# A graph-network edge loop: new instruction order on every engine, and the splitting into high and low parts moved between GpSimd, ScalarE and VectorE

### What does this kernel compute?

```python
edge_feat = jnp.concatenate([x[src], x[dst], edge_attr], axis=-1)   # x: layer-normalised nodes
h = mish(edge_feat @ W1 + b1)            # mish(x) = x * tanh(softplus(x))
messages = mish(h @ W2 + b2)
agg = jax.ops.segment_sum(messages, dst, num_segments=x.shape[0])
```

### Which lines change?

The edge loop's streams of all five engines are rewritten. What they compute stays the same.

- Attributes: they are loaded twice side by side by two DMAs, transposed unsplit, and split after the transpose: ScalarE's copy rounds all 128 rows, then VectorE overwrites rows 64 to 127 with the remainder. GpSimd's cast and subtraction go.
- The remainder of the messages, `msg_lo`, is computed half (tile 1 of the pair) by GpSimd, half (tile 0) by VectorE.
- The order in each stream is new; ScalarE's and VectorE's last operations on a pair's message lie one step later than before, the gather from the second table is issued one step later, and TensorE takes the transposes of gathered rows in two parts and the low-part matmuls of the second layer one step later.

The diff, cut to its core (first ScalarE, then VectorE, GpSimd, SyncE and TensorE):

```diff
-                if second:
-                    act.wait_ge(S["ln2"], g + 1)
-                    nc.scalar.activation(a2, a2, ACT.Exp, scale=-1.0).then_inc(S["quot2"], 1)
+                if exists(f):
+                    act.wait_ge(S["ln2"], f + 1)
+                    nc.scalar.activation(a3, a3, ACT.Exp, scale=-1.0).then_inc(S["quot2"], 1)
...
-                    nc.scalar.activation(eaT[:, n % 2, :], ps_1[:, n % 2, 0, :], ACT.Copy).then_inc(S["eaT_ready"], 1)
+                    nc.scalar.activation(eaT[:, n % 2, :], ps_1[:, n % 2, 0, :], ACT.Copy).then_inc(S["eaT_hi"], 1)
...
+            for s in range(FIRST, LAST + 1):
+                p, r, g, f, m, n, l = s, s - 1, s - 2, s - 3, s - 4, s + 1, s + 2
+                a1, h, a2, a3 = act1[:, p % 2], act1[:, r % 2], act2[:, g % A2], act2[:, f % A2]
...
+                if exists(m):
+                    add_sums(m, 0)
+                if exists(f):
+                    if f >= 2:
+                        dve.wait_ge(S["sum_ps"], f - 1)
+                    dve.wait_ge(S["msg_ready"], f + 1)
+                    nc.vector.tensor_copy(msg_hi[:, f % 2], a3).then_inc(S["msg_hi_ready"], 1)
+                if exists(g):
+                    dve.wait_ge(S["exp2"], g + 1)
+                    nc.vector.tensor_scalar(a2, a2, EXP_MAX, 1.0, ALU.min, ALU.add).then_inc(S["inc2"], 1)
+                if exists(r):
+                    dve.wait_ge(S["h_hi"], r + 1)
+                    nc.vector.tensor_tensor(hTl[:, r % 2], h, f32(hTh[:, r % 2]), ALU.subtract).then_inc(S["h_lo"], 1)
+                if exists(n):
+                    dve.wait_ge(S["eaT_hi"], n + 1)
+                    nc.vector.tensor_tensor(eaT[EDIM:, n % 2, :], ps_1[EDIM:, n % 2, 0, :], f32(eaT[EDIM:, n % 2, :]), ALU.subtract).then_inc(S["eaT_lo"], 1)
+                if exists(m):
+                    add_sums(m, 1)
+                if exists(f):
+                    dve.wait_ge(S["msg_hi_ready"], f + 1)
+                    nc.vector.tensor_tensor(msg_lo[:, f % 2, 0], a3[:, 0], f32(msg_hi[:, f % 2, 0]), ALU.subtract).then_inc(S["msg_lo0_ready"], 1)
...
-                    nc.gpsimd.tensor_copy(ea_hl[:, k, :, 0:EDIM], ea_sl[:, b % IN]).then_inc(S["ea_hi"], 1)
-                    pool.wait_ge(S["ea_hi"], b + 1)
-                    nc.gpsimd.tensor_tensor(ea_hl[:, k, :, EDIM:2 * EDIM], ea_sl[:, b % IN], f32(ea_hl[:, k, :, 0:EDIM]), ALU.subtract).then_inc(S["split"], 1)
...
-                    nc.gpsimd.tensor_tensor(msg_lo[:, m % 2], act2[:, m % 3], f32(msg_hi[:, m % 2]), ALU.subtract).then_inc(S["msg_lo_ready"], 1)
+                    nc.gpsimd.tensor_tensor(msg_lo[:, p % 2, 1], act2[:, p % A2, 1], f32(msg_hi[:, p % 2, 1]), ALU.subtract).then_inc(S["msg_lo1_ready"], 1)
...
-                        sp.dma_start(ea_sl[:, k, j, :], ea_scr[bass.ds(first, P), :]).then_inc(ea_in[k], 16)
+                        for half in range(2):
+                            sp.dma_start(ea_sl[:, k, j, half * EDIM:(half + 1) * EDIM], ea_scr[bass.ds(first, P), :]).then_inc(ea_in[k], 16)
...
+            for s in range(FIRST, LAST + 1):
+                p, n, r, g, m = s, s + 1, s - 1, s - 2, s - 4
...
+                    gathered_bank(p, 1).then_inc(S["gath_read"], 1)
...
+                    lo_tile(g, 1)
...                   # lin1 of pair p, 8 matmuls
+                    lo_tile(g, 0).then_inc(S["lin2_ps"], 1)
...                   # sums of pair m, 4 matmuls
+                    hi_tile(r, 1)
...                   # transposes of the attributes of pair n
+                    hi_tile(r, 0)
...
+                    pe.wait_ge(*loaded(both_gath, GA, n, 32))
+                    pe.wait_ge(S["eaT_lo"], n + 1)
+                    gathered_bank(n, 0)
```

More of the change, by code:

```diff
@@ L615, in edge_phase @@
     src_table, dst_table, ea_scr, idx_scr = T["src_table"], T["dst_table"], T["ea_scr"], T["idx_scr"]
-    IN, GA, E2 = 4, 3, 2 * P
+    IN, GA, A2, E2 = 4, 3, 3, 2 * P
     ctx, sems = ExitStack(), []
@@ L627, in edge_phase @@
         idx_sl = sb("idx_sl", [P, IN, 2, 3], I32)
-        ea_sl = sb("ea_sl", [P, IN, 2, EDIM])
-        ea_hl = sb("ea_hl", [P, 2, 2, 2 * EDIM], F32R)
+        ea_sl = sb("ea_sl", [P, IN, 2, 2 * EDIM])
         eaT = sb("eaT", [2 * EDIM, 2, E2], F32R)
@@ L632, in edge_phase @@
         act1 = sb("act1", [P, 2, KC, E2])
-        act2 = sb("act2", [P, 3, 2, HID])
+        act2 = sb("act2", [P, A2, 2, HID])
         hTh = sb("hTh", [P, 2, KC, E2], F32R)
@@ L654, in edge_phase, with exists, loaded, sums @@
         FIRST, LAST = -5, PAIRS + 3
[L656 to L663, removed]
+        def exists(p):
+            return 0 <= p < PAIRS
+        def loaded(sem_of_slot, n, p, per_pair):
+            return sem_of_slot[p % n], (p // n + 1) * per_pair
+        def sums(p):
+            return ps_1[:, (p + 1) % 2].rearrange("p d e -> p (d e)").rearrange("p (j n) -> p j n", j=2)
         act_parts = {PAIRS: (7, 0, 1, 2), PAIRS + 1: (3, 4, 5, 6)}
@@ L672, in _ @@
             for s in range(FIRST, LAST + 1):
[L673 to L679, removed]
+                p = s + 5
+                if exists(p):
+                    k = p % IN
+                    if p >= IN:
+                        sp.wait_ge(*loaded(both_gath, GA, p - IN, 32))
+                        sp.wait_ge(S["eaT_ps"], p - IN + 1)
+                        sp.wait_ge(S["dst_ready"], p - IN + 1)
                     for j in range(2):
-                        first = sp.value_load(start_i[0:1, q * 2 + j:q * 2 + j + 1], min_val=0, max_val=EDGES)
+                        first = sp.value_load(start_i[0:1, p * 2 + j:p * 2 + j + 1], min_val=0, max_val=EDGES)
                         sp.dma_start(idx_sl[:, k, j, :], idx_scr[bass.ds(first, P), :]).then_inc(idx_in[k], 16)
-                        sp.dma_start(ea_sl[:, k, j, :], ea_scr[bass.ds(first, P), :]).then_inc(ea_in[k], 16)
+                        for half in range(2):
+                            sp.dma_start(ea_sl[:, k, j, half * EDIM:(half + 1) * EDIM], ea_scr[bass.ds(first, P), :]).then_inc(ea_in[k], 16)
                 if s == PAIRS - 3:
@@ L690, in _ @@
             for s in range(FIRST, LAST + 1):
[L691 to L694, removed]
+                p = s + 1
+                if exists(p):
+                    k = p % GA
+                    pool.wait_ge(*loaded(src_gath, GA, p, 32))
                     for j in range(2):
                         pool.indirect_dma_start(out=gath[:, k, j, :], out_offset=None, in_=dst_table[:, :],
-                                                in_offset=bass.IndirectOffsetOnAxis(ap=idx_sl[:, b % IN, j, 1:2], axis=0),
+                                                in_offset=bass.IndirectOffsetOnAxis(ap=idx_sl[:, p % IN, j, 1:2], axis=0),
@@ L698, in _ @@
                                                 compute_op=ALU.add).then_inc(both_gath[k], 16)
[L699 to L704, removed]
+                p = s + 3
+                if exists(p):
+                    k = p % GA
+                    pool.wait_ge(*loaded(idx_in, IN, p, 32))
+                    if p >= GA:
+                        pool.wait_ge(S["gath_read"], p - GA + 1)
@@ L716, in _ @@
[L716 to L720, removed]
-                    nc.gpsimd.tensor_tensor(msg_lo[:, m % 2], act2[:, m % 3], f32(msg_hi[:, m % 2]), ALU.subtract).then_inc(S["msg_lo_ready"], 1)
+                                                in_offset=bass.IndirectOffsetOnAxis(ap=idx_sl[:, p % IN, j, 0:1], axis=0)).then_inc(src_gath[k], 16)
@@ L722, in _ @@
+                p = s - 3
+                if exists(p):
+                    pool.wait_ge(S["msg_hi_ready"], p + 1)
+                    if p >= 2:
+                        pool.wait_ge(S["sum_ps"], p - 1)
+                    nc.gpsimd.tensor_tensor(msg_lo[:, p % 2, 1], act2[:, p % A2, 1], f32(msg_hi[:, p % 2, 1]), ALU.subtract).then_inc(S["msg_lo1_ready"], 1)
                 for w in pool_parts.get(s, ()):
@@ L730, in _ @@
             for s in range(FIRST, LAST + 1):
[L731 to L738, removed]
-                if second:
+                p, g, f, n = s, s - 2, s - 3, s + 1
+                a1, a2, a3 = act1[:, p % 2], act2[:, g % A2], act2[:, f % A2]
+                if exists(f):
+                    act.wait_ge(S["ln2"], f + 1)
+                    nc.scalar.activation(a3, a3, ACT.Exp, scale=-1.0).then_inc(S["quot2"], 1)
+                if exists(p):
+                    act.wait_ge(S["lin1_ps"], p + 1)
+                    if p >= 2:
+                        act.wait_ge(S["h_lo"], p - 1)
+                    nc.scalar.activation(a1, ps_1[:, p % 2], ACT.Exp).then_inc(S["exp1"], 1)
+                if exists(g):
                     act.wait_ge(S["lin2_ps"], g + 1)
-                    if g >= 3:
-                        act.wait_ge(S["msg_lo_ready"], g - 2)
+                    if g >= A2:
+                        act.wait_ge(S["msg_lo0_ready"], g - A2 + 1)
+                        act.wait_ge(S["msg_lo1_ready"], g - A2 + 1)
```

(154 more changed lines are left out.)

14 lines of the change are left out of this document (2 added, 12 removed).

### Where does the old version spend its time?

How to read it: one execution, slowest core, us unless ns; L and a number is a source line. 1 busy time by engine, 2 the same in 40 slices (tenths; PEclk the granted TensorE clock), 3 DMA queues, 4 the chain that set the end, 5 groups by cost and what they waited for, 6 DMA issues and landing times. The chain is left out here.

```text
span 1414.6 us, 20672 instructions
## 1 busy us (share of the span) xinstructions
PE 1145.5 (81%) x5823; PEld 912.1 (64%) x5824; DVE 1108.9 (78%) x1627; ACT 852.9 (60%) x1061; POOL 913.7 (65%) x755
## 2 busy tenths in 40 slices
PE   0992888889889899899898889889838997559972
PEld 0671666777677677677677777767626775558861
DVE  3840579999999999999999999999864876743364
ACT  1311667777777777777777777777843543333341
POOL 1333788898888888889889889888431210454410
PEclk9996899999999999999999999999968997679965
DMA  5534554554554554455455455455210111634452
GB/s 145 200 116 98 117 107 96 109 114 96 107 111 101 102 111 106 98 111 110 98 109 112 96 110 113 96 106 108 81 38 23 37 44 44 189 106 131 127 164 101
DMA packets 113398, 148.00 MB, mean 105 GB/s; under 512 B 55389, under 2 KB 63980, under 8 KB 113225
## 3 DMA queue, kind: packets, MB, share of 16 engines
q0 software_dynamic: 40912, 101.69, 32.8%
q1 hardware_dynamic: 72377, 45.20, 11.6%
q10 hardware_dynamic: 16, 0.02, 0.0%
HBM read 136.29 MB, written 15.66 MB: 107 GB/s over the span
## 5 line engine op out<-in xcount | busy, mean ns | idle before, releaser
L696 POOL DMA_INDIRECT gath<-dst_table,idx_sl x166 | 283.8, 1709 | 49.7 <-issue 27.2
L828 PE MATMUL ps<-W2l,hTh 128*128 128x512 f32 x664 | 264.2, 398 | 0.0
L828 PE MATMUL ps<-W2h,hTh 128*128 128x512 f32 x664 | 263.5, 397 | 0.0
L721 POOL TENSOR_TENSOR msg_lo<-act,msg_hi 128x1024 fp32r<-128x1024 f32 x83 | 213.3, 2570 | 33.9 <-DVE msg_hi L800 33.9
L706 POOL DMA_INDIRECT gath<-src_table,idx_sl x166 | 171.6, 1034 | 76.7 <-issue 50.3
L806 DVE TENSOR_TENSOR dloc<-idx_sl,block_off 128x2 f32<-128x2 int32 x83 | 180.3, 2172 | 14.9 <-DMA idx_sl<-idx_scr 14.9
L828 PE MATMUL ps<-W2h,hTl 128*128 128x512 f32 x664 | 174.9, 405 | 0.4 <-DVE hTl L795 0.2
L828 PEld LDWEIGHTS ps<-W2l,hTh 128*128 128x128 f32 x664 | 125.7, 189 | 30.6
L828 PEld LDWEIGHTS ps<-W2h,hTh 128*128 128x128 f32 x664 | 126.0, 190 | 26.4
L793 DVE TENSOR_TENSOR agg<-agg,ps 125x512 f32 x166 | 112.9, 680 | 31.0 <-DVE agg L793 23.3
L746 ACT ACTIVATE act<-act 128x1024 f32<-128x1024 f32 x83 | 88.2, 1062 | 77.6 <-DVE act L782 77.6
(11 more groups left out here) (315 smaller groups left out, 2852.2 us busy)
## 6 DMA issues: line engine op xcount, KB each, us to landing
f_w_raw<-in_L_ffn_w_dram SPq DMA_DIRECT2D x32, 512.0 KB, 4.6
ea_sl<-ea_scr SPq DMA_DIRECT2D x166, 32.0 KB
ea_scr<-in_edge_attr_dram POOLq DMA_DIRECT2D x1, 5000.0 KB, 20.6
w_raw<-in_L_gnn_W_dram SPq DMA_DIRECT2D x3, 1024.0 KB, 18.6
idx_sl<-idx_scr SPq DMA_DIRECT2D x166, 1.5 KB, 1.7
gath<-src_table,idx_sl POOLq DMA_INDIRECT x166, 4.2
gath<-dst_table,idx_sl POOLq DMA_INDIRECT x166, 5.2
x_raw<-in_x_dram SPq DMA_DIRECT2D x5, 500.0 KB
```

What stands on the lines that cost most here:

```text
L696: pool.indirect_dma_start(out=gath[:, k, j, :], out_offset=None, in_=dst_table[:, :], in_offset=bass.IndirectOffsetOnAxis(ap=idx_sl[:, b % ...
L721: nc.gpsimd.tensor_tensor(msg_lo[:, m % 2], act2[:, m % 3], f32(msg_hi[:, m % 2]), ALU.subtract).then_inc(S["msg_lo_ready"], 1)
L828: return nc.tensor.matmul(ps_2[:, r % 2, j, :], part[:, r % 2, d, j * P:(j + 1) * P], weights[:, d, :], start=False, stop=last)
```

### What were the times without the change?

| what | value |
|---|---|
| time, median of 3 runs | 1415.14 us (1413.94 to 1417.71) |
| the profiled execution's own time | 1416.24 us |
| its span | 1414.6 us |
| TensorE matmul busy | 1145.5 us (81%) |
| VectorE busy | 1108.9 us (78%) |
| ScalarE busy | 852.9 us (60%) |
| GpSimd busy | 913.7 us (65%) |
| mean granted TensorE clock | 0.933 |

### What was predicted before the run?

VectorE was taken to bound the edge loop at 10.58 us per pair; minus 1.1, minus 0.27, plus 0.62 and plus 0.33 made minus 0.4 us, times 83 pairs 35 us: 1382 us, range 1345 to 1405 us.

### Faster or slower?

The edit saved 4.3% of the run time.

The changed kernel took 1354.93 us (median of 4 runs, 1354.05 to 1355.46) against 1415.80 us (4 runs, 1413.94 to 1417.71): a ratio of 0.9569, 95% interval 0.9553 to 0.9586, 60.9 us faster. The span of its profiled execution is 1352.9 us.

The account below looks back on a forecast made before the run.

Parts of the forecast that it names:

- The stall: Edge loop: VectorE's `dloc` stands still under GpSimd's `msg_lo`, about 2.2 us per pair; halving that subtraction gives minus 1.1 us.
- VectorE bounds the loop: Edge loop: VectorE, 145.66 of 150 us busy, sets the pair's 10.58 us.
- GpSimd's dropped attribute work gives nothing: Edge loop on GpSimd: its attribute cast and subtraction have slack, so dropping them gives nothing.
- The attributes' low part, plus 0.33 us: VectorE's new attribute remainder, 256 elements, sized from the 512-element `agg` add of 679 ns: plus 0.33 us per pair.
- Setting the `agg` adds apart, minus 0.27 us: VectorE's two adds into `agg`: separating them removes the wait between them, 19.2 us over 71 pairs, minus 0.27 us.
- VectorE's half of the messages' low part, plus 0.62 us: VectorE takes over half of `msg_lo`, sized as half of the 1239 ns of `hTl`: plus 0.62 us per pair.
- The waits of VectorE have their producers done earlier: Edge loop's new order: each VectorE wait has its producer done some tenths of a us earlier, so its stream stays dense.
- The loop through ScalarE's copy, VectorE's remainder and the transposes: Strongest way to slower: a three-engine loop, stall staying; 0.15 us more per pair gives 1427 us; chance of slower 0.08.

### Why was the prediction right, and where its steps were not?

The forecast was 1382 us, 1345 to 1405; 1354.9 us lies inside, 27 us below the middle. Its sum was 0.4 us less per pair of tiles; an undisturbed pair became 0.66 us shorter. The sum came as near as it did because its errors partly cancelled: the stall gave 0.14 us less and a new operation cost 0.13 us more than forecast, while 0.5 us of gains on other operations were not in it. A smaller part of the 27 us is the loop's start, where the kernel before lost about 10 us in its first two pairs and the changed one nothing.

The main cause of the measured gain is two parts of the change together: the messages' low part halved between GpSimd and VectorE, and the new order. With the attribute split left on GpSimd, halving alone takes 24 us off (1415.7 to 1391.4 us), the new order alone 14 us (to 1402.1 us), both together 110 us (to 1306.0 us). In the old order a wait between VectorE's two adds into `agg` and a slower high part give back part of what the halving saves; in the new order without the halving GpSimd's stream, as full as before, sets the time. The third part, the attribute split by ScalarE and VectorE, costs 49 us: with it alone put back on GpSimd (and the attributes loaded once) the kernel took 1306.0 us instead of 1354.9.

- **The stall: right, and 0.14 us too large.** I said that VectorE stands still while GpSimd computes the messages' low part, about 2.2 us per pair, and that half of it would stay, whichever operation met it: minus 1.1 us. VectorE's two-element subtraction `dloc` went from 2.36 to 0.15 us, and the low part of `h` (`hTl`), which meets GpSimd now, from 1.24 to 2.31 us; from start to start that is 2.16 us less and 1.20 us more, so minus 0.96 us. It scales as said: with the messages' low part all on GpSimd `hTl` took 3.43 us, all on VectorE 1.21 us and the kernel 1311.5 us. The Trainium skill's page "SBUF — State Buffer", section "Who interferes with whom", has this as an exclusive lock on a pair of ports that the two engines share, which a VectorE operation meets in a two-port mode, or with two SBUF inputs against a GpSimd operation that reads SBUF. The traces agree: subtractions with both inputs in SBUF stood still for 1.1 or 2.2 us, while a multiply with one input in PSUM, begun 0.67 us into a GpSimd subtraction, ran at its usual 1.22 us.
- **VectorE bounds the loop: half right.** In the changed kernel it does. But GpSimd's stream was just as full in the kernel before: 133.7 of 150 us busy, plus 0.3 us ahead of each gather issue, and it waited for VectorE only twice in 70 pairs. I gave it slack because VectorE's share was larger. With the new order alone VectorE was idle for 23% of the time, and GpSimd's stream set 1402.1 us. So the halving did two things: it shortened VectorE's stall and freed GpSimd. That it takes 96 us off with the attributes split either way (1402.1 to 1306.0 us, 1451.3 to 1354.9 us) is no sign of one mechanism: in the first pair of kernels it frees GpSimd's stream, in the second it shortens `hTl` from 3.43 to 2.31 us and ends a loop of waits.
- **GpSimd's dropped attribute work gives nothing: wrong in the old order.** In the kernel before, it stood beside VectorE's one-hot and high part of the message; the one-hot took 0.67 us instead of 0.41, and a pair 10.58 instead of 10.22 us at the end of the loop, where no attributes were left. The shorter one-hot (0.27 us) and high part (0.07 us) are gains that my sum had not. But they aren't the move's own: in the new order, with the split back on GpSimd, its operations fall beside ones that they delay by under 0.1 us.
- **A term left out: `h` and its rounding.** From start to start they became 0.11 and 0.06 us shorter. It goes with the order: from its start to the next, `h` took 1.24 us in the kernel before, 1.26 us at the end of its loop, where no attributes were left, and 1.26 us with the halving alone, but 1.14 us with the new order alone, which puts `dloc` between `h` and its rounding.
- **The attributes' low part, plus 0.33 us: mis-sized.** It took 0.46 us from its start to the next, and TensorE waits for it 0.54 us a pair. With the split back on GpSimd the pair was 0.55 us shorter (9.92 to 9.37), of which about 0.1 us is a shorter stall. I scaled the time of an add by its elements, and part of the time did not scale: the add of 512 took 0.69 us, this one of 256 0.43 us.
- **Setting the `agg` adds apart, minus 0.27 us: right**, 0.28 us. **VectorE's half of the messages' low part, plus 0.62 us: right**, 0.60 us.
- **The waits of VectorE have their producers done earlier: right** in the changed kernel, where VectorE's waits are almost gone. The loop through ScalarE's copy, VectorE's remainder and the transposes, which I named as the way to slower, shows in the waits of another kernel: with all of the messages' low part on GpSimd it costs VectorE 0.59 us a pair, and the kernel takes 1451.3 us. With the halving VectorE does not wait on it.

### What carries over to other kernels?

When two engines exclude each other, a short operation with a long time in the profile, ending with an operation of the other engine or one own duration behind it, is a sign of a stall, and the stalled engine's busy share counts it as work. Moving work from GpSimd to VectorE can then shorten VectorE's own stream: 0.6 us of work came for 1.1 us of stall. Before an engine is called free, add up its stream over one step with the gaps at its issues. Test the parts of a combined change alone and together: here two parts gave 24 and 14 us alone and 110 us together, and the third cost 49 us, hidden in a gain of 61 us.

### What did the runs show of the hardware that I had not expected?

- The exclusion works both ways. GpSimd's subtraction of 128x128 takes 0.46 us by itself and took 1.42 us where it was issued just behind the start of VectorE's `hTl` (612.92 against 612.81 us; `hTl` kept its 1.22 us); that was in the old order with the messages' low part halved. In these rows the one that starts first goes on.
- The issue of the adding gather on GpSimd is not of fixed length: 1.72 us on average in the kernel before, 2.08 us in the changed one, 1.79 us with the attribute split back on GpSimd. What lengthens it I have not tested.
- A lower busy share can go with a faster kernel: with the new order alone VectorE was 77% busy and the kernel took 1402.1 us, in the kernel before it was 97% busy, stalls counted, and the kernel took 1415.7 us.
